# Segmented linear attention with a gated feed-forward: the third memory application as two 64-column matmuls, half a projection moved ahead of the first one, the output projection in four parts

**Profile.** The page is one execution under the profiler, slowest core; times in us unless marked ns, Lnnn a source line. Parts: engine busy times, 40 slices in busy tenths (PEclk is TensorE's granted clock), DMA queues, the critical chain, the costliest instruction groups (busy, mean ns, idle before and its releaser), DMA issues.

```text
span 894.6 us, 19543 instructions
## 1 busy us (share of the span) xinstructions
PE 866.6 (97%) x6140; PEld 792.0 (89%) x6140; DVE 617.6 (69%) x1670; ACT 516.1 (58%) x1285; POOL 669.4 (75%) x603
## 2 busy tenths in 40 slices
PE   7999999999999999999999999999999999999997
PEld 4888988898989898998889888989898988899997
DVE  8787776878587877777677867786777766743322
ACT  5866665656565656665666646565656466633332
POOL 4999979876996879787978698769968799523323
PEclk9999999999999999999999999999999999999999
DMA  7400010000000010001000100001000000000112
GB/s 237 137 1 1 8 61 2 0 6 29 31 1 6 0 61 1 0 6 60 1 0 6 60 1 0 6 16 45 1 6 0 25 1 1 14 25 24 36 47 59
DMA packets 20986, 22.93 MB, mean 26 GB/s; under 512 B 1888, under 2 KB 18624, under 8 KB 20928
## 3 DMA queue, kind: packets, MB, share of 16 engines
q1 hardware_dynamic: 20928, 22.33, 8.0%
HBM read 15.76 MB, written 2.11 MB: 20 GB/s over the span
## 4 chain that ended last, share of the span: by engine, by line
PE 75%; DVE 13%; issue 5%; POOL 3%; ACT 2%; DVEq 0%; DMA 0%; POOLq 0%; ACTq 0%
PE pj L1028 9%; PE pj L1030 9%; PE pj L1029 9%; PE cb L1199 7%; PE cb L1211 6%; PE sx L1082 4%; PE sx L1029 4%; PE sx L1030 4%; PE sx L1028 4%; PE tr L1257 3%; PE sx L1239 3%; PE tr L1226 2%; DVE mem L874 2%; DVE att L911 2%; PE tr L1239 2%
## 5 line engine op out<-in xcount | busy, mean ns | idle before, releaser
L381 POOL TENSOR_SCALAR hit<-idx_now,small 128x544 f32<-128x544 int32 x128 | 281.1, 2196 | 9.5
L387 POOL TENSOR_TENSOR w_acc<-w_acc,hit 128x272 f32<-128x272 f32 x256 | 201.2, 807 | 13.2
L622 ACT ACTIVATE att_mem<-cb,small 64x128 f32<-64x128 f32 x256 | 92.7, 362 | 51.8 <-DVE small L882 45.6
L1028 PE MATMUL pj<-xT_hi,w_hi 128*128 128x512 f32 x254 | 111.0, 437 | 0.1
L889 DVE SCALAR_TENSOR_TENSOR delta<-cb,small,vb 64x128 f32<-64x128 f32 x256 | 89.7, 350 | 17.6 <-ACT att_mem L622 3.7
L1030 PE MATMUL pj<-xT_hi,w_lo 128*128 128x512 f32 x254 | 100.5, 396 | 0.0
L1029 PE MATMUL pj<-xT_lo,w_hi 128*128 128x512 f32 x254 | 99.9, 393 | 0.0
L557 ACT ACTIVATE prob<-sx,small 128x128 f32<-128x128 f32 x256 | 74.1, 391 | 39.3 <-DVE small L838 39.3
L487 ACT ACTIVATE v<-pj 128x512 f32<-128x512 f32 x64 | 37.6, 588 | 95.5 <-PE pj L1030 95.4
L480 POOL TENSOR_TENSOR hT_lo<-h_f,hT_hi 128x512 fp32r<-128x512 f32 x24 | 32.4, 1357 | 78.3 <-ACT hT_hi L487 78.3
L874 DVE TENSOR_TENSOR mem<-cb,mem 128x258 f32<-128x258 f32 x128 | 54.3, 425 | 48.5 <-PE cb L1199 46.5
(11 more groups left out here) (155 smaller groups left out, 2489.0 us busy)
## 6 DMA issues: line engine op xcount, KB each, us to landing
idx_now<-looked SPq DMA_DIRECT2D x8, 272.0 KB, 2.4
looked<-w_acc SPq DMA_DIRECT2D x8, 272.0 KB, 2.4
xn<-in_L_attn_x SPq DMA_DIRECT2D x4, 512.0 KB, 6.9
w_raw<-in_L_attn_Wk SPq DMA_DIRECT2D x8, 256.0 KB, 2.9
w_raw<-in_L_attn_Wq SPq DMA_DIRECT2D x8, 256.0 KB, 3.4
w_raw<-in_L_attn_Wv SPq DMA_DIRECT2D x8, 256.0 KB, 3.7
xn<-in_L_attn_Wo SPq DMA_DIRECT2D x1, 2048.0 KB, 8.2
x_in<-in_L_attn_x SPq DMA_DIRECT2D x16, 128.0 KB, 2.6
```

The lines of the kernel that those rows point to most:

```text
L381: nc.gpsimd.tensor_scalar(hit[:, k % 2, :], idx_now[:, :], float(k), lut_bc[:, k:k + 1], ALU.is_equal, ALU.mult).then_inc(hit_done, 1)
L387: done = nc.gpsimd.tensor_tensor(w_acc[:, cols], w_acc[:, cols], hit[:, k % 2, cols], ALU.add)
L622: nc.scalar.activation(att_mem[rows, h, seg - 1, :], cb[h][rows, b * V1:b * V1 + DK], ACT.Copy, scale=r_den[rows, h, b:b + 1])\
L1028: mm(out_, a_hi, b_hi, start=first, stop=False)
```

**Starting point.**

| | us |
|---|---|
| time, median of 3 runs | 896.88 (896.6 to 897.53) |
| profiled execution: its own time | 896.43 |
| its span in the trace | 894.6 |
| TensorE matmuls (PE) busy | 866.6 (97%) |
| VectorE (DVE) busy | 617.6 (69%) |
| ScalarE (ACT) busy | 516.1 (58%) |
| GpSimd (POOL) busy | 669.4 (75%) |
| chain that ended last, by engine | PE 75%, DVE 13%, issue 5%, POOL 3%, ACT 2% |

**Computes.**

```python
# attention: 16 heads, DK = DV = 128, segments of 64 tokens, 4 segments in turn
def step(carry, seg):
    mem, z = carry
    qq, kk, vv = seg
    sigma_q = elu(qq) + 1.0
    scores = einsum('bhsk,bhtk->bhst', qq, kk) / sqrt(DK)
    scores = where(causal_mask, scores, -inf)
    att_dot = softmax(scores, axis=-1) @ vv
    att_mem = sigma_q @ mem / (sigma_q @ z)
    sigma_k = elu(kk) + 1.0
    delta = vv - sigma_k @ mem / (sigma_k @ z)
    mem_new = mem + einsum('bhsk,bhsv->bhkv', sigma_k, delta)
    z_new = z + sigma_k.sum(axis=-2)
    att = beta * att_mem + (1.0 - beta) * att_dot
    out = att.reshape(Bsz, SEG, H * DV) @ Wo
    return (mem_new, z_new), out

# feed-forward: weights are looked up, lut[idx], in a table of 16 values
h = silu(xn @ lut[gate_idx].T) * (xn @ lut[up_idx].T)
g = silu(h @ lut[down_idx].T)
out = x + attention(xn) * g
```

**Patch.** Five parts. (1) In `apply(3)` each of the two matmuls of a head has weights of 64 columns, without the zero columns, and writes its own 64 rows of the PSUM tile, with no accumulation. (2) In steps with an output projection the first half of projection part 3 (3 of 6 matmuls) stands ahead of `apply(1)`. (3) The output projection is in four parts of 12 matmuls at other places of the step. (4) 14 instead of 10 matmuls run on TensorE before the first data are there. (5) At the start VectorE makes sigma of k of the first block ahead of the norm of the second and third block, and ScalarE makes the reciprocal deviation of the last two blocks one projection part later.

```diff
--- before.py
+++ after.py
@@ -684,7 +684,7 @@
                     first_rstd(1)
                 if i == 1:
                     split_hi(0, V_)
-                if i == 2:
+                if i == 3:
                     first_rstd(2)
                 if i in (3, 5):
                     for c in range(NC):
@@ -801,8 +801,6 @@
             aggregate(1)
             statistics(slice(2 * TPB, 3 * TPB))
             refine(1)
-            normalise(1)
-            aggregate(2)
 
             def betas_ready(n):
 
@@ -970,9 +968,11 @@
                 other(range(NFT_GU, NFT))
 
             sigma(0, 0, 0, first=True)
+            normalise(1)
+            aggregate(2)
+            sigma(0, 0, 1, first=True)
             statistics(slice(3 * TPB, NT))
             aggregate(3)
-            sigma(0, 0, 1, first=True)
             refine(2)
             normalise(2)
             for c in range(NC):
@@ -1031,7 +1031,7 @@
 
 
             pe.wait_ge(pool_set, 3)
-            for _ in range(10):
+            for _ in range(14):
                 mm(sx[1][:, :].rearrange("p (k t) -> p k t", t=P), ident_b[:, :],
                    ident_b[:, :].unsqueeze(1).to_broadcast((P, TPB, P)), start=True, stop=True)
             pe.wait_ge(pool_set, 8)
@@ -1051,7 +1051,7 @@
                         if n == (t + 1) * TPB - 1:
                             done.then_inc(xnT_done, 1)
 
-            def project(w, hp, tb, i):
+            def project(w, hp, tb, i, halves=range(NC)):
 
                 kind = i // 2
                 pe.wait_ge(w_lo_done, 3 * hp + kind + 1)
@@ -1060,7 +1060,7 @@
                 out_ = pj[i % 2]
                 if kind < 2:
                     cols, toks = slice((i % 2) * DK, (i % 2 + 1) * DK), slice(tb * TB, (tb + 1) * TB)
-                    for c in range(NC):
+                    for c in halves:
                         done = mm3(out_[:, :], W_hi[:, c, cols], W_lo[:, c, cols], xT_hi[:, c, toks], xT_lo[:, c, toks],
                                    c == 0, c == NC - 1)
                 else:
@@ -1070,7 +1070,8 @@
                         for c in range(NC):
                             done = mm3(out_[:, n * HW:(n + 1) * HW], xT_hi[:, c, toks], xT_lo[:, c, toks],
                                        W_hi[:, c, :], W_lo[:, c, :], c == 0, c == NC - 1)
-                done.then_inc(proj_done, 1)
+                if NC - 1 in halves:
+                    done.then_inc(proj_done, 1)
 
             def scores(w, h):
 
@@ -1087,10 +1088,10 @@
 
                 if part == 0:
                     pe.wait_ge(wo_lo_done, RUN)
-                for r in range(part * RUN // 2, (part + 1) * RUN // 2):
+                for r in range(part * RUN // 4, (part + 1) * RUN // 4):
                     done = mm3(out_[:, 0:D], attT_hi[:, r, :], attT_lo[:, r, :], wo_hi[:, r, :], wo_lo[:, r, :],
                                r == 0, r == RUN - 1)
-                if part == 1:
+                if part == 3:
                     done.then_inc(wo_done, 1)
 
             def turn_weights(fills):
@@ -1157,12 +1158,12 @@
                 front2 = not (last and t >= NB - 2)
                 w = u + 1
 
-                def fill(i, ahead=1):
+                def fill(i, ahead=1, halves=range(NC)):
 
                     if not (front if ahead == 1 else front2):
                         return
                     pe.wait_ge(proj_out, 6 * (u + ahead) + i - 1)
-                    project(u + ahead, hp + (t + ahead) // NB, (t + ahead) % NB, i)
+                    project(u + ahead, hp + (t + ahead) // NB, (t + ahead) % NB, i, halves)
 
                 with_wo = t % 2 == 0 and not first
 
@@ -1212,8 +1213,9 @@
                                           mem[:, h, b, :], start=True, stop=True)
                         else:
                             for a in range(2):
-                                done = mm(cb[h][:, 0:V1], sig[:, par, h, (4 + 6 * a) * SEG:(6 + 6 * a) * SEG],
-                                          mem[:, h, 1 - a, :], start=a == 0, stop=a == 1)
+                                block = 4 + 7 * a
+                                done = mm(cb[h][a * SEG:(a + 1) * SEG, 0:V1], sig[:, par, h, block * SEG:(block + 1) * SEG],
+                                          mem[:, h, 1 - a, :], start=True, stop=True)
                         done.then_inc(app_done, 1)
 
                 def pt(h):
@@ -1271,11 +1273,14 @@
                 other((1,))
                 pt(0)
                 other((2,))
+                if with_wo:
+                    fill(3, halves=(0,))
                 apply(1)
                 pt(1)
                 pv(0, 0)
                 other((3,))
-                fill(3)
+                fill(3, halves=(1,) if with_wo else range(NC))
+                wo_part(0)
                 if not front:
                     first_gate(0)
                 other((4,))
@@ -1288,14 +1293,15 @@
                 if not front:
                     first_gate(1)
                 if with_wo:
-                    wo_part(0)
+                    wo_part(1)
                 else:
                     score(0)
                 update(2, (0,))
                 pv(1, 0)
                 update(2, (1,))
-                wo_part(1)
+                wo_part(2)
                 pv(1, 1)
+                wo_part(3)
                 apply(3)
                 fill(5)
                 if with_wo:
@@ -1350,7 +1356,7 @@
                 step(NHP - 1, t, last=True)
 
             pe.wait_ge(attT_out, 2 + 2 * NHP * NB)
-            for part in range(2):
+            for part in range(4):
                 wo(NHP * NP - 1, part, tr[0])
             turn_weights((NFT - 1,))
```

**After the run.** The kernel needs nearly the same time, 0.3% less.

The changed kernel takes 894.37 us (median; 893.02 to 894.97) against 896.9 us before: 2.5 us less, ratio 0.997 with a 95% interval of 0.9961 to 0.9979. The profiled execution took 894.8 us, its span is 893.0 us.

What follows compares the result with a forecast made beforehand. The prediction took TensorE, busy for 97% of the span, to bound the kernel. It summed 896.9 - 4 (column tiles) - 3 (second application) - 0.5 (start) to about 889.5 us, range 883 to 898.5.

Steps and rivals of the forecast that it cites:

- TensorE bounds the kernel: Whole kernel: TensorE is busy for 97% of the span, so its own work and few waits in the 32 steps count.
- The column tiles of the third application: Third application: column halves overlap, eight slots become about five, 0.3 us less in 16 steps, less perhaps 1 us for switching.
- a shorter third application only lengthens the wait for att: About 16 steps without output projection: TensorE already waits some 0.3 us, 5.2 us in all, so the saving does not count.
- The second application starts 0.2 us sooner: Steps with an output projection: more cover for VectorE around the first application starts the second sooner, 16 x 0.2, about 3 us.
- The start gains 0.5 us: Kernel start: sigma of k comes sooner, so ScalarE does not idle 1.66 us nor TensorE 1.00 us; counted 0.5 us.
- The strongest rival: Third application: halves run in turn, switches drain, 0.4 us in 32 steps, half hidden; about 900 us; chance of slower 0.16.

**Why the prediction was right in its direction and wrong in its size.**

The forecast was 889.5 us, 7.4 us less; the change brought 2.5 us. **Main cause of the measured outcome:** the new order of the steps with an output projection removes short waits of TensorE around the first memory application. With that order alone put back, the kernel took 896.55 us instead of 894.37 us, and the 15 steps became 0.17 to 0.23 us longer. The column tiles add about 1.0 us (895.40 us with them alone undone), and the new start takes about 0.8 us back (893.55 us with it alone undone). The three sum to 2.4 of the 2.5 us.

- **TensorE bounds the kernel, so its own work and its few waits decide: right.** It is busy for 97% of the span before and after, and what was won or lost lay in its waits, its records and, at the start, its clock.
- **The column tiles of the third application save 0.3 us in some 16 steps, less 1 us for switching, 4 us in all: this term was mis-sized, it is 1.0 us.** (The steps that count are 15.) Both of its halves were off. The overlap is better than assumed: with the tile matmuls run twice the second eight records cost 0.44 us, where they cost 0.88 us one after the other, so the halves run wholly side by side. The change of array shape is dearer than assumed: with nothing lost, the stretch from the matmul ahead to the second one behind would take 0.12 + 0.44 + 0.12 = 0.68 us; it takes 1.03 us, against 1.13 us in the old form. So 0.35 of the 0.44 us saved in a step were lost at the two edges, where the array changes its shape and changes back; the prediction counted 1 us for all 16 steps. The Trainium skill (TensorEngine Tiling (Array Packing), Key Properties) says that tiles work in parallel and that a change of tiling mode drains the engine; this trace agrees with the first, with 0.11 us for a pair of records, and the 0.35 us lost at the two changes fit the second, though no run shows what they go into.
- **In the steps without an output projection a shorter third application only lengthens the wait for att: right.** That wait rose from 5.2 to 7.1 us; with the old third application put back alone it is 6.1 us, so about 1.0 us of the rise goes with the tiles. The last step of each pair of heads, which has no output projection, kept its length (21.02 us before, 21.01 us after), and a third application 0.44 us longer than the changed one did not make it longer either (21.03 us).
- **The second application starts 0.2 us sooner, 3 us in all: this step failed; the new order left that wait as it was.** The prediction read in the trace that VectorE reached the memory sum late and gave it more cover ahead of the update. VectorE did become free sooner, it even idled 0.46 us, but here it was not VectorE that was late: the sum of the second head cannot start before TensorE has ended that head's update, and nothing but 0.44 us of the first head's records stood between that update and the second head's application. From the second update to the end of the second application it took 2.47 us with the old order and with the new, and as much in the steps without an output projection. With 0.44 us of other work moved behind the update the stretch fell to 2.13 us and the kernel to 889.69 us. The 4.8 us of waits for the memory, of which the prediction took part of its 3 us, were misread too: none of them lies in a step with an output projection, and they rose to 6.0 us. The 2.2 us that the new order won came from the first application, for which the prediction had counted nothing of its own; that they lie near the 3 us counted is luck.
- **The start gains 0.5 us: this step failed; it costs about 0.8 us.** The reading of the waits was right: sigma of k comes sooner, the first projections run at 2.4 GHz and end 2.8 us sooner. But the next work of TensorE waits for another chain of VectorE, the norm of the third block and behind it the low part of the second, which ended only 0.4 us sooner. The gain became one wait of 2.55 us, and in some executions, the profiled one among them, the clock fell to 1.2 GHz behind it, so that the scores of the first block took 1.72 and 1.86 us instead of 1.05 us. With ten matmuls whose result nobody reads in that wait the clock stayed at full in the profile, the first step began at 30.47 instead of 32.07 us, and the kernel took 892.98 us. Where the clock did not fall, the first step began at 30.5 us with the new start and at 30.7 to 30.8 us with the old one, so what the new start has to give is 0.2 to 0.3 us.
- **The strongest rival, about 900 us if the halves ran one after the other and each switch drained,** was wrong in its first half and near in its second: it counted 0.4 us a step for the switches, 0.35 us are lost at them, and the overlap just pays for that.

What stays open: in the profile of the kernel before, the first step of the loop's body, which has no output projection, takes 21.7 us, in those of the changed kernel and its variants mostly 21.9 to 22.1 us, whichever part was undone; in the changed kernel's profile this takes back 1.2 us of what the other steps won. The transposes that wait there for VectorE's att start 18.2 us into the step instead of 18.0 us, so the lengthening lies in the chain that makes att. What makes that chain longer was not tried, and it may differ from one execution to the next.

**What to carry to other kernels.**

Price a change of TensorE's array shape by its two edges, not by the work between them: here eight half-width records saved 0.44 us and the edges cost 0.35 us, so tiles pay where many such matmuls stand together. To hide a round trip through another engine, put the cover behind the last instruction that the other engine waits for; cover in front of it only moves the wait. And ask of each wait that is removed what ends next: the start won 2.8 us on one chain and met a second chain 0.4 us ahead of its old place.

**What the runs showed of the hardware that was not expected.**

After TensorE had run at 2.4 GHz from about 8 us on (granted clock 1.00 from 8 to 24 us), one wait of 2.55 us at the start was followed by a stretch at the lower clock (0.79 of full from 24 to 32 us), at a cost of 1.3 to 1.6 us. The same wait left the clock alone in two of five profiles of kernels with this start, so the same start can differ by over a microsecond from one execution to the next. Two fp32 matmuls with 64-column weights in different column halves ran at the price of one (0.11 us a pair of records with 129 columns), although both contract over all 128 rows and have different moving data.
